# Two heads of a pair in 64 partitions each, and bias rows split by other engines, in a post-norm transformer block

## Chip, cores and metric

One Trainium2 chip, one launch on 8 cores. Each core computes 512 query tokens of one batch row: core 2b + h has half h of row b. The metric is the device time of the slowest core in microseconds. All times here are microseconds unless marked ns.

## The reference

```
qkv = x @ w_qkv.T + b_qkv                     # x: 4 x 1024 x 256, 16 heads of 16 features
scores = einsum(q / 4, k) + mask              # block sparse, blocks of 128: a block sees itself
                                              # and block 0; block 0 sees all, all see block 0
attn = softmax(scores) @ v
x = layernorm(x + attn @ w_out.T + b_out)
probs = softmax(x @ router_w + router_b)      # 64 experts, top 8, weights renormalised
routed = sum over e of cw[e] * (silu(x @ w1[e] + b1[e]) @ w2[e] + b2[e])
shared = sum over 2 of silu(x @ sw1 + sb1) @ sw2 + sb2
out = layernorm(x + routed + shared)
```

## The kernel before

All products run in float16 with each operand split into a high and a low half (`xh`, `xl` and so on), three products for one: high by high, low by high, high by low. ScalarE makes the highs, VectorE the lows.

**Inputs and projections.** SP loads the inputs in five pieces (`INPUT_LOADS`), weights `wa` and tokens `xk` in turn, then small inputs and the first two groups of expert weights. ScalarE makes eight highs (`input_high`, L472) and VectorE eight lows (`input_low`, L621) in the order of `INPUT_SPLITS`. TensorE makes six projections (`PROJECTIONS`: keys and queries of two column blocks, L892, each closed by a bias product, L908) into PSUM banks 0 to 5. ScalarE and VectorE turn them into the halves `kh`/`kl` and `qh`/`ql` (L478, L627); these last are aliased on `xk`. The bias rows (`braw`, `bpair`) hold 1344 columns: attention, output, router and shared biases. GpSimd splits them in two pieces of three operations each (`split_bias`, L418 to L422), and TensorE waits on its counter `s_bstep`. Values are projected later, in 16 half products (`half_values`) strewn between the maxima.

**Stacks.** The attention works in 4 quads (`NQ`) of 4 heads. A quad's heads are two pairs c, each of heads e = 0 and 1. So that one product of full depth gives high and low terms together, keys are copied by DMA into `ks`, three parts of 32 partitions: `kh`, `kl`, `kh`. Queries go into `qz` as `qh`, `qh`, `ql`, each head in rows of its own with zeros for the other head, so there is a `qz` column block for each e. Partitions 96 and 97 of `qz` hold the negated row maxima (high and low), against a constant `SROW` in partitions 96 to 127 of `ks`. The copies are issued by group (`STACK_GROUPS`): SP has the keys of groups 0 and 3 and the queries of 0 (e = 0), 1 and 3; GpSimd the queries of 0 (e = 1) and the keys of 1 and 2; ScalarE the queries of group 2. A group is three key copies and six query copies. Group 0 is pair 0 of quad 0 and group 1 pair 1 of quad 0.

**Maxima.** There are 12 entries a quad, m = 0 to 11: 6 for each pair c, in three kinds for e = 0 and 1. Each is two products (L980: 256 columns; L984: 384 columns in 64 output partitions), and then one reduction on VectorE (L654) of a PSUM bank. The entries use a ring of three banks (0, 1, 7). A list written out ahead, `ring_entries` with `ring_step`, says ahead of which step each entry stands: the first 24 (`MAX_LEAD`) at step 0, then 11 in every 6 steps (`MAX_RATE`). When a quad's twelve are read, an entry "rows" transposes them (L992, L994), VectorE makes high and low of them (`max_rows`, L662 to L667), and SP copies both into `qz` (L387). Further entries of the ring are "back" and "feature", which turn a finished quad's output.

**Steps.** A quad has 6 steps (`STEPS`), so there are 24: in step n TensorE makes the scores of a pair and a unit (`scores`, L1027) into one of two pairs of banks, ScalarE takes exp of both banks (L508), and on odd steps TensorE sums values (`sum_values`, L1038). The first step of a quad waits for its rows (`s_row`). From the step after the last "rows" entry on, banks 0 and 1 serve as a third pair for scores. TensorE takes everything in program order.

**After attention** come the output projection, the first layer norm, and 40 chunks of expert and shared products (L883). GpSimd splits the weights of the first six groups of chunks meanwhile (`split_group`), loading each next group itself (L414, 1 MB); ScalarE and VectorE split the last four. The gates of the experts are spread over partitions into four buffers `spread`, aliased on `ks` and `qz`.

Of the kernel before, what the change touches and what calls it, by code (L numbers as in the profile page):

```python
# [11 lines left out]
def post_ln_block_kernel(  # L12
# [56 lines left out]
    PAIR = 2 * HD  # L69
    KROWS = 3 * PAIR  # L70

# [80 lines left out]
    with ctx:  # L152
# [3 lines left out]
        def sem(name):  # L156
# [20 lines left out]
        qz = sb("qz", [128, NQ, 2, 2, Q], f16)  # L177
# [26 lines left out]
        spread = [w.bitcast(f32)[:, 4 * Q * r:4 * Q * r + 4 * Q].rearrange("p (c n) -> p c n", n=Q)  # L204
                  for w in (ks[:, :, :, :].rearrange("p q c n -> p (q c n)"),
                            qz[:, :, :, :, :].rearrange("p q c e n -> p (q c e n)")) for r in range(2)]
# [40 lines left out]
        s_bstep = sem("bias_split_steps")  # L247
# [8 lines left out]
        STACK_LOADS = [6, 6, 6, 9]  # L256
# [53 lines left out]
        VALUE_STEP, OUT_STEP = 6, 7  # L310

# [14 lines left out]
        def stack_rows(group, places):  # L326
# [3 lines left out]
            if len(quads) == 2:  # L330
                rows, quad_index = slice(64 * (q0 // 2), 64 * (q0 // 2) + 64), slice(q0, q0 + 2)
            else:
                rows, quad_index = slice(64 * (q0 // 2) + q0 % 2, 64 * (q0 // 2) + 64, 2), q0
            pair_index = slice(c0, c0 + 2) if len(pairs) == 2 else c0
            return [(slice(PAIR * r, PAIR * r + PAIR), rows, quad_index, pair_index) for r in places]

        def stack_keys(engine, group, signal):

            _, pairs = STACK_GROUPS[group]
            done = 3 * pairs[-1] + 1  # L340
            for part, places, ready in ((kh, (0, 2), s_qkh), (kl, (1,), s_qkl)):
                engine.wait_ge(ready, evicted[done])
                for to, rows, quads, pair in stack_rows(group, places):
                    engine.dma_start(ks[to, quads, pair, :], part[rows, pair, :]).then_inc(signal, 16)

        def stack_queries(engine, group, signal, heads=(0, 1)):

            quads, pairs = STACK_GROUPS[group]
            q0, c0 = quads[0], pairs[0]
            quad = slice(q0, q0 + 2) if len(quads) == 2 else q0  # L350
            pair = slice(c0, c0 + 2) if len(pairs) == 2 else c0
            done = 3 * pairs[-1] + 2
            for part, places, ready in ((qh, (0, 1), s_qkh), (ql, (2,), s_qkl)):
                engine.wait_ge(ready, evicted[done])
                for e in heads:
                    first = 64 * (q0 // 2) + 32 * e
                    rows = slice(first, first + 32) if len(quads) == 2 else slice(first + q0 % 2, first + 32, 2)
                    for r in places:
                        to = slice(PAIR * r + HD * e, PAIR * r + HD * e + HD)
                        engine.dma_start(qz[to, quad, pair, e, :], part[rows, pair, :]).then_inc(signal, 16)  # L360

        @block.sync
        def _(sp):
# [48 lines left out]
        def _(pool):  # L412
# [3 lines left out]
            def split_bias(cols, n):  # L416

                pool.tensor_scalar(braw[:, cols], braw[:, cols], SW, 1.0, ALU.mult, ALU.mult).then_inc(s_bstep, 1)  # L418
                pool.wait_ge(s_bstep, 3 * n + 1)
                pool.tensor_scalar(bpair[:, cols], braw[:, cols], 1.0, 1.0, ALU.mult, ALU.mult).then_inc(s_bstep, 1)  # L420
                pool.wait_ge(s_bstep, 3 * n + 2)
                pool.tensor_tensor(bpair[64:128, cols], braw[64:128, cols], bpair[64:128, cols], ALU.subtract)\  # L422
                    .then_inc(s_bstep, 1)
                pool.wait_ge(s_bstep, 3 * n + 3)


            pool.memset(ks[KROWS:128, :, :, :].rearrange("p q c n -> p (q c n)").bitcast(f32), SROW_PAIR)\
# [40 lines left out]
        def _(act):  # L468
# [24 lines left out]
            values(0)  # L493
            stack_queries(act, 2, s_stk[2])
# [112 lines left out]
        def _(dve):  # L607
# [8 lines left out]
            dve.memset(qz[:, :, :, :, :].rearrange("p q c e n -> p (q c e n)").bitcast(f32), 0.0).then_inc(s_qzero, 1)  # L616
# [27 lines left out]
            def maximum(q, m, r):  # L644
# [3 lines left out]
                pos = 2 * c + e  # L648
# [223 lines left out]
        def _(pe):  # L872
# [62 lines left out]
            pe.wait_ge(s_bstep, 3)  # L935
# [7 lines left out]
            def half_values(j):  # L943

                t = j // 2
                if j == 0:
                    pe.wait_ge(s_low, VALUE_STEP + 1)
                    pe.wait_ge(s_init, SETUP_DVE)
# [18 lines left out]

            def maxima(q, m, r):
                c, kind, e = m // 6, m % 6 // 2, m % 2
# [5 lines left out]
                bank = ring_slot(r)  # L975
                if kind < 2:
                    for t in range(2 * kind, 2 * kind + 2):

                        keys = ks[:, q, c, :].rearrange("p (b n) -> p b n", n=TB)[:, 0:t + 2:t + 1, :]
                        last = pe.matmul(ps[:, bank, 256 * (t % 2):256 * (t % 2) + 256],  # L980
                                         qz[:, q, c, e, TB * t:TB * t + TB], keys, start=True, stop=True)
                else:
                    for j in range(2):
# [336 lines left out]
```

## Time and profile before

| | us |
|---|---|
| median of 3 runs | 203.42 (203.24 to 204.94) |
| profiled execution | 203.74 |
| its longest span, core 2 | 201.9 |
| shortest span, core 5 | 193.4 |
| TensorE busy, of the span | 180.5 (89%) |
| VectorE / ScalarE / GpSimd busy | 126.4 / 106.9 / 75.0 |

A span runs from a core's first instruction to its last. The profiled execution's own time is 1.84 longer than its longest span. Busy times are sums over the whole span and say nothing about one stage. Ends of matmuls are modelled and their durations overlap, so merged rows ("x4") are read from first start to last end.

### The profile page before, as it was taken

What the parts mean: (1) busy time and instruction counts of PE and PEld (TensorE: products, weight loads), DVE (VectorE), ACT (ScalarE), POOL (GpSimd) and SP (SyncE); (2) the same over time, 40 slices, a digit from 0 to 9 for tenths busy, and PEclk for the clock granted to TensorE, in tenths of its full rate; (3) what the DMA queues carried; (4) which work ended last, traced back from release to release, by engine and by line L of the source; (5) the groups of instructions that cost most, each with busy time, mean ns of one, the idle gap of its engine ahead of it and who ended that gap; (6) DMA issues with size and microseconds to landing.
All of it is one profiled execution on the core that took longest, in us unless ns stands there. A gap on an engine that the chain in (4) does not pass through costs nothing.

```text
span 201.9 us, 4187 instructions; the slowest of 8 cores (193.4 to 201.9 us)
## 1 busy us (share of the span) xinstructions
PE 180.5 (89%) x1700; PEld 118.6 (59%) x1700; DVE 126.4 (63%) x243; ACT 106.9 (53%) x167; POOL 75.0 (37%) x100
## 2 busy tenths in 40 slices
PE   4889659899979399889999999999999999999990
PEld 1244636445656266768666766666656666666680
DVE  6699469998775301566744546787779554444474
ACT  3265311175738275459955656776667444444442
POOL 8195999999999999700000000000000000000000
PEclk9999999999999859999999999999999999999999
DMA  4997569565050505050001899974846200000003
GB/s 80 257 347 223 108 152 131 57 210 213 1 212 5 209 3 208 3 208 3 0 0 29 163 211 213 211 245 172 162 86 156 52 3 0 0 0 3 0 0 104
DMA packets 8698, 22.42 MB, mean 111 GB/s; under 512 B 1524, under 2 KB 3060, under 8 KB 7400
## 3 DMA queue, kind: packets, MB, share of 16 engines
q1 hardware_dynamic: 7192, 15.04, 33.0%
q0 software_dynamic: 1200, 6.93, 10.0%
q8 instruction: 13, 0.21, 0.5%
q10 hardware_dynamic: 288, 0.20, 0.5%
q14 instruction: 5, 0.04, 0.1%
HBM read 19.11 MB, written 0.66 MB: 98 GB/s over the span
## 4 chain that ended last, share of the span: by engine, by line
PE 63%; DVE 15%; DMA 13%; SPq 3%; ACT 2%; issue 1%; DVEq 0%; ACTq 0%
PE ps L883 53%; DMA qz<-mrl 8%; DVE mx L654 5%; DMA xk<-x_keys 4%; PE ps L1027 4%; PE ps L1038 3%; DVE xl L621 2%; DVE wal L621 2%; SPq L360 2%; DMA qz<-xk 2%; DVE gx L654 1%; DVE kl L627 1%; PE ps L1178 1%; SPq L387 1%; ACT L535 1%
## 5 line engine op out<-in xcount | busy, mean ns | idle before, releaser
L883 PE MATMUL ps<-gh,probs 128*128 128x256 f16 x320 | 54.4, 273 | 0.0
L883 PE MATMUL ps<-xh,gh 128*128 128x512 f16 (+1 forms) x172 | 47.8, 364 | 0.7 <-ACT xh L520 0.7
L551 ACT ACTIVATE wa<-ps,bcol 128x512 f32<-128x512 f32 x40 | 27.3, 686 | 34.5 <-PE ps L883 34.5
L883 PE MATMUL ps<-gl,probs 128*128 128x256 f16 x160 | 43.6, 273 | 0.0
L883 PEld LDWEIGHTS ps<-gh,probs 128*128 128x128 f16 x320 | 31.3, 98 | 11.3
L508 ACT ACTIVATE probs<-ps 128x1024 f32<-128x1024 f32 (+1 forms) x24 | 21.9, 951 | 16.1 <-PE ps L1027 16.0
L454 POOL TENSOR_TENSOR gl<-graw,gh 128x512 f16<-128x512 f32 x24 | 27.0, 1148 | 0.0
L883 PE MATMUL ps<-xh,gl 128*128 128x512 f16 (+1 forms) x86 | 24.3, 364 | 0.0
L654 DVE TENSOR_REDUCE mx<-ps 128x2 f32<-128x512 f32 x32 | 20.2, 677 | 6.3 <-PE ps L980 6.3
L883 PEld LDWEIGHTS ps<-xh,gh 128*128 128x128 f16 x172 | 16.6, 98 | 11.2 <-ACT xh L520 1.2
L769 DVE TENSOR_TENSOR probs<-xk,probs 128x512 f16<-128x512 f32 x32 | 21.9, 684 | 0.1
L562 ACT ACTIVATE probs<-xk 128x512 f16<-128x512 f32 x32 | 19.9, 623 | 2.8 <-DVE xk L764 2.8
L764 DVE TENSOR_TENSOR xk<-wa,qz 128x512 f32<-128x512 f32 x16 | 11.1, 691 | 14.4 <-ACT wa L551 14.4
L1027 PE MATMUL ps<-qz,ks 128*128 128x64 f16 (+2 forms) x176 | 14.7, 234 | 4.5 <-DMA qz<-mrl 4.3
L883 PEld LDWEIGHTS ps<-gl,probs 128*128 128x128 f16 x160 | 15.7, 98 | 1.8
L980 PE MATMUL ps<-ks,qz 128*128 128x256 f16 x64 | 11.2, 275 | 4.1 <-DMA qz<-xk 1.7
L446 POOL TENSOR_SCALAR graw<-graw 128x512 f32<-128x512 f32 x24 | 14.2, 618 | 0.3
L449 POOL TENSOR_SCALAR gh<-graw 128x512 f16<-128x512 f32 x24 | 14.1, 611 | 0.0
L883 PEld LDWEIGHTS ps<-xh,gl 128*128 128x128 f16 x86 | 8.4, 98 | 8.8
L1027 PEld LDWEIGHTS ps<-qz,ks 128*128 128x128 f16 x176 | 9.4, 103 | 7.1 <-DMA qz<-mrl 5.5
L1038 PE MATMUL ps<-probs,vs 128*17 128x64 f32 (+2 forms) x352 | 12.9, 289 | 0.3 <-ACT probs L508 0.3
L764 DVE TENSOR_TENSOR xk<-wa,ps 128x512 f32<-128x512 f32 x8 | 5.5, 688 | 11.9 <-PE ps L1178 11.9
(152 smaller groups left out, 254.1 us busy)
## 6 DMA issues: line engine op xcount, KB each, us to landing
graw<-w_ffn POOLq DMA_DIRECT2D x6, 1024.0 KB, 5.7
graw<-w_ffn SPq DMA_DIRECT2D x4, 1024.0 KB, 9.2
qz<-gate_rows SPq DMA_DIRECT2D x8, 512.0 KB, 7.4
ks<-gate_rows SPq DMA_DIRECT2D x4, 512.0 KB, 14.5
xk<-x_keys SPq DMA_DIRECT2D x2, 512.0 KB, 7.8
wa<-w_attn SPq DMA_DIRECT2D x2, 256.0 KB, 5.2
wa<-w_attn SPq DMA_DIRECT2D x1, 512.0 KB, 7.2
ks<-kh SPq DMA_DIRECT2D x2, 256.0 KB, 5.0
```

Of the source, the lines that this page charges most:

```text
L446: pool.tensor_scalar(src[:, cols], src[:, cols], SW, 1.0, ALU.mult, ALU.mult).then_inc(s_split, 1)
L449: pool.tensor_scalar(high[:, cols], src[:, cols], 1.0, 1.0, ALU.mult, ALU.mult).then_inc(s_split, 1)
L454: pool.tensor_tensor(low[:, cols], src[:, cols], high[:, cols], ALU.subtract).then_inc(s_split, 1)
L508: act.activation(probs[unit % 2][:, 2 * c:2 * c + 2, 0:w], ps[:, score_bank(n, 0):score_bank(n, 0) + 2, 0:w], ACT.Exp, scale=HD**-0.5 / SQ ...
L551: act.activation(hs[c % 4], ps[:, c % U_BANKS, :], ACT.Silu, bias=bcol[:, c:c + 1], scale=1.0 / (SX * SW)).then_inc(s_silu, 1)
L562: act.activation(hh[c % 4], hc[c % 4], ACT.Copy).then_inc(s_hh, 1)
L654: dve.reduce_max(dst, src, axis=AX.X).then_inc(s_free, 1)
L764: dve.tensor_tensor(hc[c % 4], hs[c % 4], gates, ALU.mult).then_inc(s_hc, 1)
L769: dve.tensor_tensor(hl[c % 4], hc[c % 4], hh[c % 4], ALU.subtract).then_inc(s_hl, 1)
L883: last = pe.matmul(dst, s, m, start=start and n == 0, stop=stop and n == len(terms) - 1, skip_group_check=skip)
L1027: last = pe.matmul(ps[:, score_bank(n, e), dst:dst + w], ks[:, q, c, TB * i:TB * i + TB], qz[:, q, c, e, src:src + w], start=True, stop=True)
L1038: last = pe.matmul(ps[32 * g:32 * g + HD + 1, SUMS, dst:dst + w], vs[:, i, 4 * q + g, :], probs[unit % 2][:, g, src:src + w], start=u == 0 ...
```

## The change

- `ks` and `qs` (formerly `qz`) have one layout: head e of a pair has 64 partitions (`HEAD_ROWS`), and in them each feature has 4 (`PARTS`): three parts and one for the row maxima. Part r of feature i of head e is partition 64 e + 4 i + r. `qs` has no column block for each e and half the size. A stack of queries is three copies for six, to every fourth partition; the row copies go to two partitions each, 64 apart. `ks` is filled with the constant in whole, `qs` with zeros.
- Scores and maxima are products of 64 rows, the two heads in turn into two banks. The maxima of both heads are issued together, so the ring list has pairs: 12 pairs ahead, then 6 pairs in 6 steps. The "rows" entry stands at the same place in the ring, but by the list the row sets of quads 1, 2 and 3 come at steps 1, 7 and 13, before at 2, 8 and 15. The third pair of score banks is thus used from step 14 on, before from 16.
- GpSimd's `split_bias` is gone. ScalarE makes the bias highs in two pieces of 512 and 832 columns (ahead of the seventh and after the eighth input high), VectorE the lows on partitions 64 to 127 (after the sixth input low, and after the third of the six `qk_low`). The small lows move behind it.
- SP issues the copies for the keys of group 0, the queries of 1, the keys and queries of 3; GpSimd the queries of 0 and keys of 1 and 2, and starts its weight split only when VectorE's setup lows are done; ScalarE the queries of 2.
- The fourth spread buffer is a tensor of its own.

```diff
@@ -66,17 +66,16 @@
-    PAIR = 2 * HD
-    KROWS = 3 * PAIR
+    PARTS = 4
+    HEAD_ROWS = PARTS * HD
 
     UNITS = 3
     STEPS = 2 * UNITS
     MAXIMA = 12
-    MAX_RATE = 11
+    MAX_RATE = 6
 
-    MAX_LEAD = 24
-    ROWS_LAG = 2
+    MAX_LEAD = 12
...
@@ -111,11 +110,11 @@
-        for m in range(first, min(last, NQ * MAXIMA + ROWS_LAG)):
-            if m < NQ * MAXIMA:
-                ring_entries.append(("max", m // MAXIMA, m % MAXIMA))
+        for m in range(2 * first, min(2 * last, NQ * MAXIMA + 2), 2):
+            for e in range(2 * (m < NQ * MAXIMA)):
+                ring_entries.append(("max", m // MAXIMA, m % MAXIMA + e))
                 ring_step.append(n)
-            if m >= MAXIMA and m % MAXIMA == ROWS_LAG - 1:
+            if m >= MAXIMA and m % MAXIMA == 0:
...
@@ -323,41 +325,25 @@
+            for part, places, ready, done in parts:
+                engine.wait_ge(ready, evicted[3 * pairs[-1] + done])
+                for r in places:
+                    engine.dma_start(stacks[r:128:PARTS, quad, pair, :], part[rows, pair, :]).then_inc(signal, 16)
 
         def stack_keys(engine, group, signal):
+            stack(engine, group, ks, ((kh, (0, 2), s_qkh, 1), (kl, (1,), s_qkl, 1)), signal)
+
+        def stack_queries(engine, group, signal):
+            stack(engine, group, qs, ((qh, (0, 1), s_qkh, 2), (ql, (2,), s_qkl, 2)), signal)
...
@@ -374,9 +360,9 @@
+            sp.wait_ge(s_pool, 1)
             stack_keys(sp, 0, s_stk[0])
             sp.wait_ge(s_qzero, 1)
-            stack_queries(sp, 0, s_stk[0], (0,))
             stack_queries(sp, 1, s_stk[1])
             stack_keys(sp, 3, s_stk[3])
             stack_queries(sp, 3, s_stk[3])
@@ -384,7 +370,8 @@
                 for j, part in enumerate((mrh, mrl[:, :])):
-                    sp.dma_start(qz[KROWS + j:KROWS + j + 1, q, :, :, :], part).then_inc(s_row[q], 16)
+                    row = PARTS * (j + 1) - 1
+                    sp.dma_start(qs[row:128:HEAD_ROWS, q, :, :], part).then_inc(s_row[q], 16)
...
@@ -432,9 +408,6 @@
-            pool.wait_ge(s_blo, 2 * 16)
-            split_bias(slice(0, B_OUT), 0)
-            split_bias(slice(B_OUT, BW), 1)
@@ -458,9 +431,12 @@
-            stack_queries(pool, 0, s_key[0], (1,))
+            stack_queries(pool, 0, s_key[0])
             for group in range(1, len(STACK_GROUPS) - 1):
                 stack_keys(pool, group, s_key[group])
+            pool.wait_ge(s_low, OUT_STEP + 1)
+            pool.wait_ge(s_blow, len(BIAS_SPLITS))
+            pool.wait_ge(s_sml, 2)
@@ -483,14 +459,23 @@
+            def bias_high(n):
+                act.wait_ge(s_blo, 2 * 16)
+                cols = BIAS_SPLITS[n]
+                act.activation(bpair[:, cols], braw[:, cols], ACT.Copy, scale=SW).then_inc(s_bhigh, 1)
+
             for step in range(OUT_STEP + 1):
+                if step == VALUE_STEP:
+                    bias_high(0)
                 input_high(step)
+            bias_high(1)
@@ -634,10 +619,22 @@
-            for step in range(OUT_STEP + 1):
+            for step in range(VALUE_STEP):
                 input_low(step)
+            bias_low(0)
+            for step in range(VALUE_STEP, OUT_STEP + 1):
+                input_low(step)
+            for n in range(3):
+                qk_low(n)
+            bias_low(1)
             small_lows()
-            for n in range(6):
+            for n in range(3, 6):
                 qk_low(n)
...
@@ -965,25 +963,31 @@
+                banks = [ring_slot(r), ring_slot(r + 1)]
+                for j in range(2):
+                    for e in range(2):
+                        head = head_rows(e)
+                        if kind < 2:
+                            t = 2 * kind + j
+                            keys = ks[head, q, c, :].rearrange("p (b n) -> p b n", n=TB)[:, 0:t + 2:t + 1, :]
+                            last = pe.matmul(ps[:, banks[e], 256 * j:256 * j + 256],
+                                             qs[head, q, c, TB * t:TB * t + TB], keys, start=True, stop=True)
+                        else:
+                            last = pe.matmul(ps[64 * j:64 * j + 64, banks[e], 0:384], qs[head, q, c, 0:HALF],
+                                             ks[head, q, c, 256 + 384 * j:640 + 384 * j], start=True, stop=True)
+                        if j == 1:
+                            last.then_inc(s_ring, 1)
@@ -1024,8 +1028,8 @@
                     for e in range(2):
-                        last = pe.matmul(ps[:, score_bank(n, e), dst:dst + w], ks[:, q, c, TB * i:TB * i + TB],
-                                         qz[:, q, c, e, src:src + w], start=True, stop=True)
+                        last = pe.matmul(ps[:, score_bank(n, e), dst:dst + w], ks[head_rows(e), q, c, TB * i:TB * i + TB],
+                                         qs[head_rows(e), q, c, src:src + w], start=True, stop=True)
```

## Rows read from the trace of the kernel before

**Rows 1.** Spans and granted TensorE clock of three cores.
```profile
core 0: 200.9 us, clock 0.968
...
core 2: 201.9 us, clock 0.983
...
core 5: 193.4 us, clock 0.987
```
**Rows 2.** The page's chain that ended last, core 2, by line.
```profile
PE ps L883 53%; DMA qz<-mrl 8%; DVE mx L654 5%; DMA xk<-x_keys 4%; PE ps L1027 4%; PE ps L1038 3%; DVE xl L621 2%; DVE wal L621 2%; SPq L360 2%; DMA qz<-xk 2%; DVE gx L654 1%; DVE kl L627 1%; PE ps L1178 1%; SPq L387 1%; ACT L535 1%
```
**Rows 3.** Timeline of core 2, inputs and projections: start, length, engine, line, tiles, count.
```profile
7.42 0.63 DVE L621 SCALAR_TENSOR_TENSOR wal<-wa,wah 128x512 f16<-128x512 f32 x1
...
11.61 1.96 POOL L422 TENSOR_TENSOR bpair<-braw,bpair 64x768 f16<-64x768 f32 x1
...
11.98 2.13 DVE L621 SCALAR_TENSOR_TENSOR wal<-wa,wah 128x512 f16<-128x512 f32 x1
...
13.06 1.15 ACT L472 ACTIVATE wah<-wa 128x512 f16<-128x512 f32 x2 [0.73 <-DMA wa<-w_attn]
...
21.99 0.67 DVE L627 SCALAR_TENSOR_TENSOR xk<-ps,xk 128x512 f16<-128x512 f32 x1
```
**Rows 4.** Waits of core 2: who waited for whom, total, times, longest.
```profile
PEld ps L892 <- DVE xl L621: 2.5, 4, 1.1
```
**Rows 5.** Timeline of core 2, copies and maxima; in brackets idle time and its releaser.
```profile
20.88 6.90 SPq L360 DMA_DIRECT2D qz<-xk  x9
...
25.19 2.48 DVE L654 TENSOR_REDUCE mx<-ps 128x2 f32<-128x512 f32 x4 [2.53 <-PE ps L980]
...
30.53 2.48 DVE L654 TENSOR_REDUCE mx<-ps 128x2 f32<-128x512 f32 x4 [1.93 <-PE ps L980]
...
40.01 0.35 PE L984 MATMUL ps<-ks,qz 128*64 128x384 f16 x2 [0.24 <-DVE mx L654]
...
40.89 0.38 PE L980 MATMUL ps<-ks,qz 128*128 128x256 f16 x2
```
**Rows 6.** Chain that ended last, core 2, in order of time: start, length, what.
```profile
27.00 3.06 DMA qz<-xk
...
54.31 5.25 DMA qz<-mrl
...
63.48 0.36 DVE ps L662
...
65.03 5.34 DMA qz<-mrl
```
**Rows 7.** The same chain on core 0.
```profile
7.86 7.24 DMA wa<-w_attn
...
30.38 2.48 DVE mx L654 x4
```
**Rows 8.** Timeline of ScalarE, core 5: first exp, first of quad 2, last two.
```profile
39.55 2.89 ACT L508 ACTIVATE probs<-ps 128x1024 f32<-128x1024 f32 x3 [1.88 <-PE ps L1027]
...
57.15 1.94 ACT L508 ACTIVATE probs<-ps 128x1024 f32<-128x1024 f32 x2 [1.17 <-PE ps L1027]
...
69.26 1.51 ACT L508 ACTIVATE probs<-ps 128x768 f32<-128x768 f32 x2 [0.34 <-PE ps L1027]
```
**Rows 9.** Timeline of ScalarE, core 2: first and last exps.
```profile
41.09 2.95 ACT L508 ACTIVATE probs<-ps 128x1024 f32<-128x1024 f32 x3 [1.72 <-PE ps L1027]
...
77.78 1.51 ACT L508 ACTIVATE probs<-ps 128x768 f32<-128x768 f32 x2 [1.12 <-PE ps L1027]
```
**Rows 10.** Timeline of ScalarE, core 0: first and last exps.
```profile
44.59 1.02 ACT L508 ACTIVATE probs<-ps 128x1024 f32<-128x1024 f32 x1 [5.38 <-PE ps L1027]
...
76.77 1.51 ACT L508 ACTIVATE probs<-ps 128x768 f32<-128x768 f32 x2 [0.33 <-PE ps L1027]
```
**Rows 11.** Timeline of GpSimd, core 2: one of six loads of expert weights.
```profile
54.15 0.61 POOL L414 DMA_DIRECT2D graw<-w_ffn  x1 [0.30 <-POOL gl L454]
```
**Rows 12.** One stretch of core 0: busy time of each engine, then granted clock, DMA share, GB/s.
```profile
36.00:49.00 13.00, 8.93 (x63) 5.00 (x64) 8.64 (x17) 3.62 (x5) 12.25 (x19) 0.74 0.47 167
```

More of the change, by code:

```diff
@@ L176, in post_ln_block_kernel @@
         ks = sb("ks", [128, NQ, 2, L], f16)
-        qz = sb("qz", [128, NQ, 2, 2, Q], f16)
+        qs = sb("qs", [128, NQ, 2, Q], f16)
+        last_spread = sb("last_spread", [128, 4 * Q])
         cwt = sb("cwt", [128, Q], f16)[:, :]
@@ L203, in post_ln_block_kernel @@
         oacc = [braw[:, Q * r:Q * r + Q] for r in range(2)]
-        spread = [w.bitcast(f32)[:, 4 * Q * r:4 * Q * r + 4 * Q].rearrange("p (c n) -> p c n", n=Q)
-                  for w in (ks[:, :, :, :].rearrange("p q c n -> p (q c n)"),
-                            qz[:, :, :, :, :].rearrange("p q c e n -> p (q c e n)")) for r in range(2)]
+        ksf, qsf = (w.bitcast(f32) for w in (ks[:, :, :, :].rearrange("p q c n -> p (q c n)"),
+                                             qs[:, :, :, :].rearrange("p q c n -> p (q c n)")))
+        spread = [w.rearrange("p (c n) -> p c n", n=Q)
+                  for w in (ksf[:, 0:4 * Q], ksf[:, 4 * Q:8 * Q], qsf, last_spread[:, :])]
         gate_t = probs[0][0:E, 0, :]
@@ L246, in post_ln_block_kernel @@
         s_pool = sem("pool_setup_steps")
[L247 removed]
+        s_bhigh, s_blow = sem("bias_high"), sem("bias_low")
         s_split = sem("ffn_weight_split_steps")
@@ L255, in post_ln_block_kernel @@
         s_qkh, s_qkl, s_v = sem("qk_high"), sem("qk_low"), sem("values_ready")
-        STACK_LOADS = [6, 6, 6, 9]
+        STACK_LOADS = [3, 3, 3, 6]
         POOL_LOADS = [3, 3, 3, 0]
@@ L310, in post_ln_block_kernel @@
         VALUE_STEP, OUT_STEP = 6, 7
+        BIAS_SPLITS = [slice(0, 2 * D), slice(2 * D, BW)]
         SPLIT_CHUNK = 9
@@ L324, in input_parts, with stack @@
             return s_in[load], scale, *(w[:, k, cols] for w in tiles)
-        def stack_rows(group, places):
+        def stack(engine, group, stacks, parts, signal):
             quads, pairs = STACK_GROUPS[group]
@@ L330, in stack_rows @@
             if len(quads) == 2:
-                rows, quad_index = slice(64 * (q0 // 2), 64 * (q0 // 2) + 64), slice(q0, q0 + 2)
+                rows, quad = slice(64 * (q0 // 2), 64 * (q0 // 2) + 64), slice(q0, q0 + 2)
             else:
-                rows, quad_index = slice(64 * (q0 // 2) + q0 % 2, 64 * (q0 // 2) + 64, 2), q0
-            pair_index = slice(c0, c0 + 2) if len(pairs) == 2 else c0
-            return [(slice(PAIR * r, PAIR * r + PAIR), rows, quad_index, pair_index) for r in places]
@@ L337, in stack_keys @@
-        def stack_keys(engine, group, signal):
[L339 to L360, printed above, removed]
@@ new lines, in stack @@
+                rows, quad = slice(64 * (q0 // 2) + q0 % 2, 64 * (q0 // 2) + 64, 2), q0
+            pair = slice(c0, c0 + 2) if len(pairs) == 2 else c0
+            for part, places, ready, done in parts:
+                engine.wait_ge(ready, evicted[3 * pairs[-1] + done])
+                for r in places:
+                    engine.dma_start(stacks[r:128:PARTS, quad, pair, :], part[rows, pair, :]).then_inc(signal, 16)
+        def stack_keys(engine, group, signal):
+            stack(engine, group, ks, ((kh, (0, 2), s_qkh, 1), (kl, (1,), s_qkl, 1)), signal)
@@ L493, in _ @@
             values(0)
+            act.wait_ge(s_qzero, 1)
             stack_queries(act, 2, s_stk[2])
@@ L635, in small_lows, with bias_low @@
                     .then_inc(s_sml, 1)
-            for step in range(OUT_STEP + 1):
-                input_low(step)
+            def bias_low(n):
+                cols = BIAS_SPLITS[n]
+                dve.wait_ge(s_bhigh, n + 1)
+                dve.scalar_tensor_tensor(bpair[HALF:128, cols], braw[HALF:128, cols], SW, bpair[HALF:128, cols],
+                                         ALU.mult, ALU.subtract).then_inc(s_blow, 1)
+            for step in range(VALUE_STEP):
+                input_low(step)
+            bias_low(0)
[4 more added lines that the diff above has]
+            bias_low(1)
             small_lows()
-            for n in range(6):
+            for n in range(3, 6):
                 qk_low(n)
@@ L647, in maximum @@
                 bank = ring_bank[r]
-                pos = 2 * c + e
+                pos = 2 * e + c
                 if kind < 2:
@@ L934, in _ @@
             projection(0, 1, ((0, 1),))
-            pe.wait_ge(s_bstep, 3)
+            pe.wait_ge(s_blow, 1)
             pe.wait_ge(s_init, 1)
@@ L947, in half_values @@
                     pe.wait_ge(s_low, VALUE_STEP + 1)
+                    pe.wait_ge(s_blow, 2)
                     pe.wait_ge(s_init, SETUP_DVE)
@@ L966, in ring_slot, with head_rows @@
                 return ring_bank[r]
+            def head_rows(e):
+                return slice(HEAD_ROWS * e, HEAD_ROWS * e + HEAD_ROWS)
             def maxima(q, m, r):
-                c, kind, e = m // 6, m % 6 // 2, m % 2
+                c, kind = m // 6, m % 6 // 2
                 if m == 0 or q == 0 and m == MAXIMA // 2:
@@ L974, in maxima @@
                         pe.wait_ge(s_key[group], 16 * POOL_LOADS[group])
[L975 to L983, printed above, removed]
-                        last = pe.matmul(ps[64 * j:64 * j + 64, bank, 0:384], qz[:, q, c, e, 0:HALF],
-                                         ks[:, q, c, 256 + 384 * j:640 + 384 * j], start=True, stop=True)
-                last.then_inc(s_ring, 1)
+                banks = [ring_slot(r), ring_slot(r + 1)]
[12 more added lines that the diff above has]
+                            last.then_inc(s_ring, 1)
             def rows(q, r):
@@ L1078, in _ @@
                     if kind == "max":
-                        maxima(q, m, r)
-                        values_after(q * MAXIMA + m + 1)
+                        if m % 2 == 0:
+                            maxima(q, m, r)
+                            values_after(q * MAXIMA + m + 2)
                     elif kind == "rows":
```

13 lines of the change are left out of this document (2 added, 11 removed).

## Prediction, made before the changed kernel was run

> **What bounds the kernel now.** I read the cores first: core 2 is the slowest at 201.9 us, core 0 has 200.9, and core 5 stands at 193.4 with the same program [rows 1]. Then the chain that ended last, in shares and in order of time. 53% of it is one line of TensorE products, nearly all of it the expert stage after attention [rows 2]. The change does not touch that stage. From the end of the last exp (79.29 on core 2, 78.28 on core 0 [rows 9, 10]) to the end of the span both cores need 122.6 us. So the question is when the last exp ends.
>
> Ahead of it there are three stages. (1) Inputs and projections. VectorE's low halves are on the chain. One of 512 columns took 0.63 at 7.42, while GpSimd computed nothing; the one at 11.98 took 2.13, and over most of it lies GpSimd's subtraction of bias rows, 1.96 from 11.61 [rows 3]. (2) Copies of keys and queries into `ks` and `qz`, and the first 24 maxima. The first six start at 25.19, and VectorE then stands still 1.93 until the copies for the second pair of heads are in: SP issued nine query copies in a row for 6.90 us [rows 5]. (3) The four quads. Before a quad's scores its maxima go as rows through SP into `qz`. On core 2 such a copy ends the wait ahead of each of quads 1, 2 and 3; the last two stand on the chain with 5.25 and 5.34 [rows 6]. Core 5 hardly waits: from its first exp (39.55) to its last (70.78) are 31.2 us, against 38.2 on core 2 (41.09 to 79.29) [rows 8, 9]. It shows what the quads cost without row waits, and what a kernel that loses them can win.
>
> **The change, part by part.**
> *Bias rows.* GpSimd's six operations leave. ScalarE gets a 512-column and an 832-column high, by its 0.6 for 512 [rows 3] about 0.6 and 0.9. The first fits ahead of the load that lands at 13.06, where ScalarE was idle 0.73; the second stands between the last weight high and the six evictions. VectorE gets two lows, 0.63 and 832/512 × 0.63 = 1.0, and its seven contended lows fall back to 0.63 as nothing runs on GpSimd. They no longer follow each other but ScalarE's highs: the last ends at 14.9 (13.06 + 1.15 + 0.63). TensorE waited 2.5 us in four places for these lows [rows 4]; the first is bound by the data, so I take 1.5 off and put its last projection at 19.4. The last query high then ends at 20.0, and VectorE, whose third low follows the third high and ends at 18.1, does bias (1.0), two small lows (an estimate of 0.5 by their columns) and three more of 0.6: 21.45 for core 2, where it was 22.66 [rows 3]. The third low releases the first query copies.
> A core whose last weight load is late gains less. On core 0 it lands at 15.10 [rows 7]: ScalarE needs 1.15, 0.9 and some 0.5 (the two small highs), so its evictions start at 17.6, the third low ends at 20.0, and after 1.5 of bias and small lows and three more lows VectorE is done at 23.4. Here the split costs time that GpSimd had hidden.
> *Memsets.* `ks` is now filled in whole, on 128 partitions for 32, with the same columns; `qs` has half of `qz`'s. Both lie before 8 us, ten ahead of the first copy: nothing. GpSimd's weight split now waits for VectorE's setup lows, but on every core these end before GpSimd has issued its key copies: nothing either, and if it were late by 1 or 2 us, the first expert group is read some 40 us after its split. Should GpSimd's extra copies be slow, the cost is under 1 us.
> *Copies.* Each query stack is 3 copies for 6. SP has 12 for 21, ScalarE 3 for 6, GpSimd the same number. The copies for the second pair were last issued at 27.0 and landed at 30.06, 3.1 later [rows 5, 6]; now SP issues one copy after VectorE's last low. Core 2: 21.45 + 0.6 + 3.1 = 25.1. The first six maxima need the third low plus the same issue and landing and six half-value products, 21.7; they run 22.1 to 25.5 (3.4 us as before). So VectorE restarts at 25.6 instead of 30.53: 4.9 saved. Core 0: 23.4 + 3.7 = 27.1 against first maxima ending at 27.8: restart 27.8 instead of 30.38 [rows 7]: 2.6 saved. Stepped destinations (every fourth partition) are not in this trace: zero, or up to 1 us either way.
> *Maxima in pairs.* VectorE reads them one after the other, 0.62 each [rows 5], as before. A pair takes two of three banks; it is filled while VectorE reads the second half of the last pair (0.6), and two rounds of 256 columns took 0.38 even in series. From the restart to the first exp core 2 needed 10.56 (30.53 to 41.09 [rows 5, 9]); I add 0.5 for bubbles (bounds 0 and 2).
> *64-row products.* No row shows row halves side by side. The nearest are column halves: two products of 384 columns in 64 output partitions each took 0.35 together, where two of 256 in the full array took 0.38 [rows 5]; in series the former would be the longer ones. So I count halves as concurrent: scores and maxima, 5632 columns each and quad, together 4.7 us at 2.4 GHz, fall to half. Bounds: nothing, and 2.3 a quad. On core 5 quads 0 and 1 took 17.6 us (39.55 to 57.15 [rows 8]), TensorE being nearly full. VectorE is next: 24 maxima of 0.6 and 0.5, two row sets of 1 and a normalization are 16.3. Then quads 2 and 3, 13.6 before (57.15 to 70.78), are ScalarE's: 12 exps and two copies, 1.94 for two of the wide ones and 1.51 for the last two [rows 8], about 6.2 a quad; with start-ups 13.2. Sum 29.5 for 31.2.
> *Order.* By the lists in the code the row sets move from steps 2, 8 and 15 to 1, 7 and 13; the quads that need them start at 6, 12 and 18. A set needs 1.55 on VectorE and for SP's first issue (63.48 to 65.03) and 5.3 in the second copy [rows 6], 6.9. Five steps of 1.4 in quads 0 and 1 (16.3 over 12) about cover it; five of 1.1 in quad 2 leave 1 us and more, less the start-up counted above. The copy at 54.31 met a 1 MB weight load that GpSimd had issued at 54.15 [rows 6, 11]. The loads move by 1 to 2 us and the copies by more, so collisions become less regular; I keep 1.0 for all of it (bounds 0 and 4).
>
> **The sum.** Core 2: 201.9 − 4.9 + 0.5 − (38.2 − 30.5) = 189.8. Core 0: 27.8 + 10.56 + 0.5 + 30.5 = 69.4 for the last exp, + 122.6 = 192.0. The slowest core is then one with a late load. Around the span lie 203.74 − 201.9 = 1.84, and the median of the three runs is 0.3 below that execution: 192.0 + 1.5 = 193.5.
>
> **Two rules of the Trainium skill weighed against this.** GpSimd's split of the first six expert groups ends in the low eighties (an estimate: the split of group 2 ends with the load at 54.15 [rows 11], and the stretch of a group, from the work before it, is about 10), while the expert stage would begin near 78; VectorE's low halves there read two SBUF inputs. On core 5 all this begins 8.5 us sooner than on core 2 and takes no longer: 70.78 + 122.6 is its span of 193.4 [rows 1, 8]. So I count nothing. "SBUF — State Buffer", section "SBUF: two separate sides", says that such operations lock each other out for a whole instruction; by it the slowdown of rows 3 would come back for some 4 us and cost up to 4, and core 5 speaks against that.
>
> **Rivals.**
> (a) The halves don't run side by side, or turning between full and half array costs time. For it: no row halves in the trace; against it: the column halves. The quads cost core 5's 31.2 again, plus some 0.1 at about 20 turns that are not hidden: 193.5 + 1.7 + 2 = 197. "TensorEngine Tiling (Array Packing)", section "Tiling Modes", says that a change of mode drains the engine; no row here prices that.
> (b) TensorE falls to its lower clock level between 24 and 40, as half of its maxima work is gone and it waits for VectorE. Core 0 had a granted clock of 0.74 from 36 to 49 [rows 12] and reached its first exp 14.2 us after the restart, not 10.56. Part of that is a row copy. 193.5 + 3.7 = 197.2.
> (c) The row copies stay last. They now write two partitions for one; at 3 us more each they would put 2.5 into three quads: 201.
> (d) Slower than before: the lower level holds through all of attention, since short products with waits keep the engine idle. Core 0's factor 14.2/10.56 = 1.35 on the 41.6 us from restart to last exp is 14.5: 208. It decides from a stretch of 24% on (9.9 of 41.6).
> (e) Better: late loads are no later than core 2's, and no row wait is left: 190.
>
> **Chances.** Forecast (191.5 to 196) 0.5; (a) 0.12; (b) 0.17; (c) 0.09; (d) 0.04; (e) 0.08. Range 189 to 198.5, which takes in all but (c) and (d). A measurement of this kernel tells about 1%. Faster by over 1% 0.92, within 1% 0.04, slower 0.04.
>
> **What would show it.** VectorE's lows at 0.63 from 9 to 16 us; first maxima near 22 to 24 and no stop at the second pair; paired score products of 512 columns ending within 0.02 of each other; row sets one and two steps earlier; first to last exp near 30 us; clock at the upper level throughout; 122.6 us from there to the end. The forecast is wrong if copies to stepped partitions land later, if pairs leave VectorE idle, or if the expert stage stretches under GpSimd's split.

## The result, and the profile of the changed kernel

Slower: 217.62 us against 204.13 in alternate runs on one chip, six executions (216.21 to 225.94) and four (203.24 to 204.94); ratio 1.066, 95% interval 1.051 to 1.080. The forecast was 193.5, in a range of 189 to 198.5.

The cores come first, as in [rows 1]. These are all eight in the profiled execution, which took 217.18.

```profile
core 0: 215.4 us, clock 0.831
core 1: 214.5 us, clock 0.831
core 2: 200.3 us, clock 0.949
core 3: 192.7 us, clock 0.979
core 4: 196.2 us, clock 0.969
core 5: 195.6 us, clock 0.971
core 6: 195.1 us, clock 0.969
core 7: 193.5 us, clock 0.970
```

Two cores are 14 and 15 us longer than the slowest of the other six, and their mean granted clock is 0.83. The page of core 0 shows when, in 40 slices of 5.4 us, clock in tenths:

```profile
PEclk9998768555888888888888888888888899999997
```

The steps of the granted clock on core 0 are 1.0, then 0.81 from 13.4 us (0.81 × 2.4 GHz = 1.95), the lower level of 1.2 GHz (0.5) from 25.5 to 28.9 and from 39.1 to 52.8, again 0.81 to 173.3, then 1.0. Core 1 goes to 0.81 at 13.6 and leaves it at 173.5. Cores 2 to 7 are at 1.0 apart from stretches at 0.5, and no core of the profile before has 0.81. In the five other executions 2, 4, 4, 6 and 8 cores had a mean of 0.80 to 0.85; never none.

What 0.81 costs in the expert stage is read from one 20 us window (length; busy and count of PE, PEld, DVE, ACT, POOL; granted clock; DMA share; GB/s). Core 0:

```profile
100.00:120.00 20.00, 20.00 (x118) 12.76 (x117) 6.98 (x11) 8.69 (x15) 0.00 (x0) 0.81 0.42 84
```

and core 3 in the same window:

```profile
100.00:120.00 20.00, 20.00 (x137) 13.25 (x136) 10.19 (x17) 11.30 (x19) 0.00 (x0) 1.00 0.97 207
```

118 products for 137 (0.86); TensorE is called busy all the time in both, so the busy share hides it. From core 0's page, the products of the expert stage:

```profile
L880 PE MATMUL ps<-gh,probs 128*128 128x256 f16 x320 | 60.3, 292 | 0.0
L880 PE MATMUL ps<-xh,gh 128*128 128x512 f16 (+1 forms) x172 | 53.5, 402 | 0.7 <-ACT xh L505 0.7
```

The first group took 273 ns each before and 292 now, as a mean. In the window above one took 306 ns, and after 176 us, at 1.0 again, 273. On core 3 the last exp ends at 70.05 and the span 122.6 later, as before. On core 0 it ends at 77.20 and the span 138.2 later: 15.6 us, the whole difference to the forecast tail.

Now the stages ahead of it, on core 3, which was at 1.0 until 37.9. These lines of VectorE's timeline are the counterpart of [rows 3] and [rows 5]:

```profile
10.52 1.29 DVE L606 SCALAR_TENSOR_TENSOR xl<-xk,xh 128x512 f16<-128x512 f32 x2 [1.10 <-ACT xh L448]
...
14.04 1.29 DVE L606 SCALAR_TENSOR_TENSOR wal<-wa,wah 128x512 f16<-128x512 f32 x2 [1.50 <-ACT wah L448]
...
18.25 1.02 DVE L625 SCALAR_TENSOR_TENSOR bpair<-braw,bpair 64x832 f16<-64x832 f32 x1
...
22.32 2.48 DVE L651 TENSOR_REDUCE mx<-ps 128x2 f32<-128x512 f32 x4 [0.59 <-PE ps L984]
...
25.95 2.54 DVE L651 TENSOR_REDUCE mx<-ps 128x2 f32<-128x512 f32 x4 [0.18 <-PE ps L984]
```

Lows are 0.65 each, the maxima begin at 22.32, and of the stop of 1.93 at the second pair 0.18 is left. The exps of core 3, first and last, are the counterpart of [rows 8 to 10]:

```profile
36.79 1.02 ACT L493 ACTIVATE probs<-ps 128x1024 f32<-128x1024 f32 x1 [1.50 <-PE ps L1031]
...
68.54 1.51 ACT L493 ACTIVATE probs<-ps 128x768 f32<-128x768 f32 x2 [0.27 <-PE ps L1031]
```

And its scores by TensorE, a pair of 512 columns and a set of 20:

```profile
46.61 0.39 PE L1031 MATMUL ps<-qs,ks 64*128 64x512 f16 x2
...
64.90 0.63 PE L1031 MATMUL ps<-qs,ks 64*128 64x128 f16 x20
```

The same two on core 5 before:

```profile
48.04 0.60 PE L1027 MATMUL ps<-qz,ks 128*128 128x512 f16 x2
...
65.78 1.08 PE L1027 MATMUL ps<-qz,ks 128*128 128x128 f16 x20
```

A pair now takes what one product took: the row halves do run side by side.

What differs ahead of 13 us is TensorE's stretch of projections. Before, on core 0 (start, length; in brackets idle time and its releaser):

```profile
9.96 0.39 PE L892 MATMUL ps<-xl,wah 128*128 128x512 f16 x1
11.20 0.39 PE L892 MATMUL ps<-xl,wah 128*128 128x512 f16 x1 [0.84 <-DVE xl L621]
```

After, on core 0, the same two products are one merged row without a stop:

```profile
10.40 0.59 PE L889 MATMUL ps<-xl,wah 128*128 128x512 f16 x2
```

### The profile page after: what moved, and what is told of

The parts are those of the page before. It is cut to its first block, busy times and chain, and to the rows that moved or that the text cites. A ratio compares the mean times of both kernels' runs of the same rounds, so it can differ in the third digit from the quotient of the medians.

```text
span 215.4 us, 4196 instructions; the slowest of 8 cores (192.7 to 215.4 us)
## 1 busy us (share of the span) xinstructions
PE 196.5 (91%) x1700; PEld 121.6 (56%) x1700; DVE 123.4 (57%) x245; ACT 108.3 (50%) x169; POOL 67.4 (31%) x94
## 4 chain that ended last, share of the span: by engine, by line
PE 72%; DVE 10%; DMA 8%; issue 4%; ACT 3%; SPq 2%; POOL 1%; DVEq 0%; ACTq 0%; POOLq 0%
PE ps L880 58%; DVE mx L651 5%; PE ps L1042 4%; DMA wa<-w_attn 3%; PE ps L984 3%; DMA qs<-mrl 2%; DMA qs<-xk 2%; PE ps L987 1%; DVE gx L651 1%; PE ps L1031 1%; PE ps L1182 1%; PE ps L1133 1%; POOL qs L340 1%; DVE braw L593 1%; ACT probs L493 1%
## 5 line engine op out<-in xcount | busy, mean ns | idle before, releaser
L880 PE MATMUL ps<-gh,probs 128*128 128x256 f16 x320 | 60.3, 292 | 0.0
L880 PE MATMUL ps<-xh,gh 128*128 128x512 f16 (+1 forms) x172 | 53.5, 402 | 0.7 <-ACT xh L505 0.7
L880 PE MATMUL ps<-gl,probs 128*128 128x256 f16 x160 | 46.7, 292 | 0.0
L880 PEld LDWEIGHTS ps<-gh,probs 128*128 128x128 f16 x320 | 33.4, 104 | 14.6 <-issue 7.4
L493 ACT ACTIVATE probs<-ps 128x1024 f32<-128x1024 f32 (+1 forms) x24 | 22.2, 954 | 14.9 <-PE ps L1031 14.9
L880 PE MATMUL ps<-xh,gl 128*128 128x512 f16 (+1 forms) x86 | 27.2, 402 | 0.0
L1042 PE MATMUL ps<-probs,vs 128*17 128x64 f32 (+2 forms) x352 | 15.2, 323 | 1.0 <-ACT braw L501 0.8
L761 DVE TENSOR_TENSOR xk<-wa,ps 128x512 f32<-128x512 f32 x8 | 5.5, 688 | 17.6 <-PE ps L1182 17.6
L419 POOL TENSOR_SCALAR graw<-graw 128x512 f32<-128x512 f32 x24 | 14.1, 617 | 0.6 <-DMA graw<-w_ffn 0.4
L422 POOL TENSOR_SCALAR gh<-graw 128x512 f16<-128x512 f32 x24 | 14.1, 609 | 0.0
L984 PE MATMUL ps<-ks,qs 64*128 64x256 f16 x64 | 8.0, 337 | 4.5 <-DVE mx L651 3.0
L761 DVE TENSOR_TENSOR xk<-wa,last_spread 128x512 f32<-128x512 f32 x8 | 5.5, 692 | 10.3 <-ACT wa L536 10.3
L1031 PE MATMUL ps<-qs,ks 64*128 64x64 f16 (+2 forms) x176 | 10.2, 251 | 1.1 <-DMA qs<-mrl 0.9
L761 DVE TENSOR_TENSOR xk<-wa,ks 128x512 f32<-128x512 f32 x8 | 5.5, 692 | 9.5 <-ACT wa L536 9.5
```

The costliest lines, as they stand in the source:

```text
L419: pool.tensor_scalar(src[:, cols], src[:, cols], SW, 1.0, ALU.mult, ALU.mult).then_inc(s_split, 1)
L422: pool.tensor_scalar(high[:, cols], src[:, cols], 1.0, 1.0, ALU.mult, ALU.mult).then_inc(s_split, 1)
L493: act.activation(probs[unit % 2][:, 2 * c:2 * c + 2, 0:w], ps[:, score_bank(n, 0):score_bank(n, 0) + 2, 0:w], ACT.Exp, scale=HD**-0.5 / SQ ...
L761: dve.tensor_tensor(hc[c % 4], hs[c % 4], gates, ALU.mult).then_inc(s_hc, 1)
L880: last = pe.matmul(dst, s, m, start=start and n == 0, stop=stop and n == len(terms) - 1, skip_group_check=skip)
L984: last = pe.matmul(ps[:, banks[e], 256 * j:256 * j + 256], qs[head, q, c, TB * t:TB * t + TB], keys, start=True, stop=True)
```

## The experiments

Below, "fell" counts executions in which at least two cores had a mean granted clock of 0.80 to 0.87 (no other core was under 0.92); "unfallen" are the others. The kernel before ran 56 times beside these experiments and fell twice (220.87 and 220.94, two cores each); its unfallen times were 202.7 to 206.3. The changed kernel fell 6 times in 6. In every profile that has it, 0.81 began between 12.4 and 14.1 us, on two neighbouring cores or several such pairs (0 and 1, 2 and 3, ...), and ended between 172 and 176. From start to end it lasted 159.6 to 162.2 on each of the 14 cores that have it in a profile.

The runs used four chips: e1 to e4 share one, e5 to e8 a second, e9 to e12 a third, e13 to e15 a fourth. The kernel before fell once in 25 on the second, once in 17 on the fourth, and in none of 7 on each of the other two.

**e1: the changed kernel, GpSimd splits the bias rows again.**

```diff
+            pool.wait_ge(s_blo, 2 * 16)
+            split_bias(slice(0, B_OUT), 0)
+            split_bias(slice(B_OUT, BW), 1)
...
-                if step == VALUE_STEP:
-                    bias_high(0)
-            bias_low(0)
```

> The changed kernel with one part undone: GpSimd splits the bias rows again, as before the change. In the changed kernel's profile cores 0 and 1 run at a granted clock of 0.81 from 13.4 us on, in the middle of the projections, and keep it through the expert stage. Theory P (the projections, no longer held up by contended lows, are too dense and bring the clock down): the clock stays at 0.97 or more on average on all cores, and the time is 194 to 198 us. Theory R (the pairs of 64-row products bring it down): cores at 0.83 as in the changed kernel, 216 to 219 us.

200.37 (196.85 to 217.95); fell 2 of 6, so undoing the part takes away most falls but not all; none was expected. Unfallen 0.969 of before (0.960 to 0.979).

**e2: the kernel before with only the bias rows moved.**

```diff
-            split_bias(slice(0, B_OUT), 0)
-            split_bias(slice(B_OUT, BW), 1)
...
+                if step == VALUE_STEP:
+                    bias_high(0)
+            bias_low(0)
```

> The kernel before with this one part of the change: bias rows split by ScalarE and VectorE. Theory P: several cores fall to 0.81 near 13 us in most executions and the time is 216 to 222 us. Theory R: no core falls, lows are faster and the time is 200 to 203 us.

220.76 (202.96 to 222.61); fell 3 of 4, on 4, 4 and 2 cores. One part alone turns the kernel before into the slow one. Its page (core 6) has the clock of the changed kernel, without the stacks, the order or the 64-row products:

```profile
PEclk9998876868888888888888888888888899999999
```

The one unfallen execution, 202.96, is 1.0 below the median before and close to its lowest (203.14): that is all we saw of what this part gains.

**e3: the changed kernel, scores and maxima over all 128 rows.**

```diff
-                return slice(HEAD_ROWS * e, HEAD_ROWS * e + HEAD_ROWS)
+                return slice(0, 128)
```

> The changed kernel with every score and maximum product over all 128 rows (so each holds the sum of both heads, and the maxima enter at half weight): layout, copies, order and bias split as changed. Theory P: cores at 0.81 as in the changed kernel, 216 to 220 us. Theory R: no core at 0.81, TensorE has 2.3 us more a quad, 195 to 199 us.

219.65; fell 5 of 6, so the 64-row products are not the cause. Four of its cores (4 to 7) ran the quads at 1.0. From first to last exp core 4 needed 35.5 and the three others 34.1. Core 6, first and last:

```profile
40.25 1.02 ACT L493 ACTIVATE probs<-ps 128x1024 f32<-128x1024 f32 x1 [2.00 <-PE ps L1031]
...
72.87 1.51 ACT L493 ACTIVATE probs<-ps 128x768 f32<-128x768 f32 x2 [0.34 <-PE ps L1031]
```

**e4: 4 warm-up products for 16. e10: 10.** These products of ones run on TensorE ahead of the inputs.

```diff
-        WARM_UPS = 16
+        WARM_UPS = 4
```

> The changed kernel with 4 warm-up products for 16, so TensorE does less ahead of the projections. Theory P: if the work ahead counts, fewer cores or none fall to 0.81, 193 to 200 us; if only the projections count, as the changed kernel. Theory R: as the changed kernel, 216 to 219 us.

> The changed kernel with 10 warm-up products for 16. With 4 nothing fell, but the upper level came late on some cores. Theory W (the warm-up and the projections together are the stretch that matters): few falls, 197 to 201 us. If 4 helped only because the first products ran at the lower level: falls as in the changed kernel, 216 to 219 us.

Four: 200.82 (198.71 to 203.95), fell 0 of 4; the upper level came only at 10.9 to 15.5 us. Ten: 209.93 (199.54 to 218.52), fell 3 of 6. With 16 it is 6 of 6. TensorE was busy for all of 9 to 14 us on six cores of e4, so the busy share there does not decide alone. What ran at the upper level, and how early, may; that was not tested apart.

**e8: the kernel before with 24 warm-ups**, the counterpart:

> The kernel before with 24 warm-up products for 16 and nothing of the change: TensorE has no gap between them and the projections, which then run dense on data long there, to about 15 us. Theory P: several cores fall to 0.81 between 13 and 16 us in some executions and those take 216 to 222 us. If it is something else of the change, none falls: 203 to 206 us.

203.47, fell 1 of 10: a miss. More warm-ups ahead of slow lows do not make the kernel before fall more often than its 2 in 56 by anything that ten executions can show.

**e5, e6: the changed kernel, TensorE held in the projections. e7: held later.**

```diff
+            pe.wait_ge(s_low, 5)      # e6: 4
             for n in range(2, len(PROJECTIONS)):
...
                 if j == 0:
+                    pe.wait_ge(s_qkl, 5)      # e7 alone, ahead of the first value product
```

> The changed kernel with one wait more: TensorE holds its projections 2 to 5 of the first half of the features until VectorE's fifth input low is done (about 1.5 us of idle near 11 us, as the contended lows gave before). Theory P (the clock falls by dense products of several cores at once, before 14 us): no or few executions with cores at 0.81, 195 to 199 us. If density there does not count, as the changed kernel, 216 to 219 us.

> The same with a shorter hold, until the fourth low (0 to 0.6 us). Theory P in a graded form: some executions fall, some do not, so times on both sides, 195 to 199 and 216 to 219 us. Were any wait at that place enough, none falls.

> Control: the changed kernel with a hold of like length (1 to 2 us) after the projections, ahead of the first value product at about 19 us. Theory P: it comes too late, cores still fall to 0.81 at 13 to 14 us, 216 to 220 us. If only the total of idle time counts, no fall, 195 to 199 us.

e5 203.27, fell 3 of 10; e6 203.93, 3 of 10; e7 218.93, 6 of 6. The hold in e5, core 0:

```profile
11.20 0.20 PE L889 MATMUL ps<-xh,wah 128*128 128x64 f16 x1 [1.51 <-DVE xl L606]
```

A stop of TensorE ahead of 13 us takes most falls away, one after it (2.2 and 4.6 long on the two cores that fell in the profile) none. Unfallen e5 and e6 take 202.6 and 203.6, not the 195 to 199 expected: on e5's slowest core the hold lasted 3.82, and e6's slowest was at 0.5 from 42.9 to 53.2 and from 70.2 to 77.1.

**e9: the changed kernel, GpSimd does its six old operations on scratch data.** ScalarE and VectorE keep the real bias rows.

```diff
+            idle_split(slice(0, B_OUT), 0)
+            idle_split(slice(B_OUT, BW), 1)
```

> The changed kernel with GpSimd doing the six operations of the old bias split again, at the same time and of the same sizes, but on scratch columns that nothing reads; ScalarE and VectorE split the bias rows as changed. It brings back only the slower lows of VectorE. Theory P (what matters is that the lows are slow and TensorE waits for them between 9 and 14 us): falls to 0.81 become rare, 0 to 2 of 6, undisturbed executions at 197 to 202 us. Rival Q (who splits the rows, or the two ScalarE operations, matters): falls in nearly every execution, 216 to 220 us.

201.07 (199.74 to 201.38), fell 0 of 4. On the same chip e10, with fast lows and ten warm-ups, fell 3 of 6; the changed kernel itself was not run there. Who computes the bias rows is thus not what counts, as far as four executions can say; that GpSimd runs beside VectorE is. On core 0 the lows are slow again and TensorE's stop is back:

```profile
11.58 1.55 DVE L625 SCALAR_TENSOR_TENSOR wal<-wa,wah 128x512 f16<-128x512 f32 x1 [0.50 <-ACT wah L467]
```

```profile
11.13 0.39 PE L908 MATMUL ps<-xl,wah 128*128 128x512 f16 x1 [0.84 <-DVE xl L625]
```

**e13: the kernel before, without that stop but with slow lows.** The first products take highs in place of lows.

```diff
-                    pe.matmul(ps[:, n, dst], (wah, wal)[a][:, k, ...], (xh, xl)[b][:, k, tokens],
+                    pe.matmul(ps[:, n, dst], (wah, wal)[a * k][:, k, ...], (xh, xl)[b * k][:, k, tokens],
...
-            pe.wait_ge(s_low, 1)
```

> The kernel before, whose products of the first half of the features read the highs in place of the lows (so the results are not the reference's), and whose TensorE therefore has no waits for lows there. VectorE's lows stay contended and slow. Theory P (dense TensorE products on real data before 14 us): 3 or more executions of 6 with cores at 0.81, 216 to 221 us. Theory V (VectorE and ScalarE at full pace beside TensorE are needed): none or one falls, 202 to 205 us.

204.76, fell 3 of 10. One window of core 0, columns as above: TensorE and VectorE are full, GpSimd nearly.

```profile
9.00:14.00 5.00, 5.00 (x36) 2.43 (x34) 5.00 (x5) 1.15 (x2) 4.75 (x4) 1.00 0.97 203
```

TensorE was full like this on cores 0 and 1; on the six others it was busy 3.68 to 4.91 of the 5 us. Three in ten is more than two in 56 and less than six in six. Packing TensorE looks like a part of it, though the run also changes the operands. Nor is the fullest core the one that falls: in the changed kernel's profile TensorE was busy 4.87 and 4.47 of these 5 us on cores 0 and 1, which fell, and 5.00 on cores 3 and 7, which did not. The rest may lie in what ScalarE and VectorE do beside it, or in when.

**e11, e12: e1 with a second zeroing on VectorE ahead of the lows, and with an extra maximum product.**

```diff
+            dve.memset(last_spread[:, :], 0.0).then_inc(s_qzero, 1)      # e11, e14
...
-                for j in range(2):
+                for j in (0, 0, 1):      # e12
```

> GpSimd splits the bias rows, and VectorE's zeroing ahead of the first low is as long as before the change (a second memset of 2048 columns). Theory P: the 2 falls in 6 of the kernel with GpSimd's bias split came from a first low 1.8 us earlier, so none or one falls here, 197 to 201 us. If the 64-row products or the order have a share of their own, 2 or more of 6 fall.

> GpSimd splits the bias rows, and the first product of each maxima pair is issued twice into the same columns (results unchanged), so TensorE is busier where the clock fell to its lower level (0.5 of full, 38 to 51 us in the changed kernel). If that level costs what rival (b) of the prediction says (2 to 4 us), no such stretch shows and undisturbed executions take 194 to 197 us, against 199.5 for their median without it. If TensorE's time there is hidden by VectorE anyway: 198 to 201 us. Falls to 0.81: as the kernel with GpSimd's bias split if the projections alone decide, more if this stage counts.

e11: 199.16 (197.1 to 200.21), fell 0 of 4, ratio 0.967 (0.958 to 0.975). e12: fell 2 of 4; unfallen 198.78 and 200.72. In its profile the stretch at 0.5 near 40 us is gone on three cores and 3.4 or 6.8 long on the others, but the two unfallen times are no better than e1's (median 199.5).

**e14: the zeroing added to the changed kernel itself. e15: e11 again**, on one chip.

> The changed kernel, bias rows split by ScalarE and VectorE, with VectorE's zeroing ahead of the first low as long as before the change. If that alone took the falls away in the kernel with GpSimd's split: 3 or fewer of 6 fall. If the bias split decides and the zeroing adds little: 5 or 6 of 6 fall, 216 to 220 us.

> The best version so far again, in more executions: GpSimd's bias split and the long zeroing, the rest as changed. Theory P: 0 or 1 fall in about 8, median 198 to 200.5 us, 2 to 3% faster than before. If the four executions without a fall were luck at the rate of 4 in 10 that the two kernels with the short zeroing had: 3 of 8 fall.

e14: 216.88, fell 6 of 6. e15: 199.1 (197.95 to 201.46), fell 0 of 6, ratio 0.974 (0.969 to 0.979). These two ran in turn on one chip and differ in the bias split alone: 6 of 6 against 0 of 6. That is the plainest evidence for the bias rows here. The zeroing does not help where the lows are fast. With GpSimd's split it may: 0 of 10 with it, 4 of 10 without (e1, e12). The kernel of e15 beats the kernel before and the changed one; its slowest core in the profile:

```profile
core 3: 197.3 us, clock 0.947
```

## Why the prediction was wrong

The step that failed is the bias rows, with the tail of 122.6 that the sum then added unchanged. The prediction counted fast lows as a gain of 1 to 1.5 us and nothing else. The lows did become fast, and TensorE's stop at 10 us did go. But with them the granted clock went to 0.81 at 13 us and stayed there through the expert stage, which the change does not touch: 138.2 for 122.6 on core 0, on some core in every execution. e2 shows that this part suffices (3 of 4), e14 and e15 that undoing it takes the falls away (6 of 6, 0 of 6; without the longer zeroing, in e1, 2 of 6 are left), and e9 that undoing only its effect on VectorE does too (0 of 4). The prediction fixed the tail from a profile in which every core ran that stage at 1.0, and never asked what that clock depends on.

None of the rivals was this. (d), the only one on the slow side, had a clock, but the lower level in attention through too little work; what came is a third value, 0.81, with denser work, and in the projections, at 13 us. The Trainium skill, in "TensorE: Matmul & The Clock Gate", section "Part 1: The HAM clock gate", describes a peak-current limiter that takes the whole die to 13/16 of the clock once three of its cores run dense matmuls, and holds it while the load lasts. 13/16 is the 0.81 seen here. But eight cores ran the expert stage at 1.0 in the profiles of the kernel before and of e15, two cores of a die fell alone, and it ended at 173 us with TensorE still full; by the rule alone both kernels would be at 0.81 in that stage, and the change still faster.

By the other steps, on cores at 1.0:

- *Inputs and copies (right).* VectorE's last input low ended at 15.3 on core 3 (forecast 14.9). Restart at the second pair was forecast for 25.6 to 27.8 and came at 25.95 on core 3, 27.65 on core 4; 28.70 on core 0, at 0.81. Stepped destinations cost nothing to see: three copies for a query stack landed in 3.4 (median on core 3).
- *Maxima bubble (right).* Core 3 needed 10.84 from restart to first exp, forecast 11.06.
- *64-row products (concurrency right, the size of the gain wrong).* Halves run side by side: 0.39 for 0.60. Yet first to last exp was 33.3 on core 3. Rival (b) is part of it: core 3 was at 0.5 from 37.9 to 44.7. The rest is seen on cores that stayed at 1.0 through attention. They needed 31.2 to 32.5 (31.25 on core 5 of e4, 31.3 on core 7 of e15), forecast 29.5. Three windows of that core 5 (quads 0 and 1 in two parts, then 2 and 3), columns as above:

```profile
39.91:49.00 9.09, 6.24 (x119) 3.37 (x119) 8.11 (x17) 5.82 (x7) 8.76 (x13) 1.00 0.58 219
49.00:58.11 9.11, 7.63 (x165) 4.37 (x165) 8.10 (x17) 6.00 (x8) 8.78 (x13) 1.00 0.33 118
58.11:71.16 13.05, 10.75 (x277) 6.65 (x275) 4.36 (x11) 11.76 (x14) 12.72 (x17) 1.00 0.23 84
```

  Quads 2 and 3 took 13.05 (forecast 13.2, right). Quads 0 and 1 took 18.2, forecast 16.3. VectorE was busy 16.2 of it, the forecast's floor (14.8 before, as the new list reads 24 maxima there where the old one read 22), but stood idle for 2.0, which the forecast had put at nothing, most of it in gaps of 0.2 and 0.6 that a maximum product ended (2.8 idle before, with TensorE full). TensorE went from 17.0 busy of 17.6 on core 5 before to 13.9 of 18.2: its saved time did not shorten the stage. The gaps fit a ring of three banks filled by pairs of two, which was not tested. This is the row from e4's VectorE that says so:

```profile
45.65 2.54 DVE L651 TENSOR_REDUCE mx<-ps 128x2 f32<-128x512 f32 x4 [0.61 <-PE ps L984]
```

  Against e3's 34.1 the half arrays still save 2.9. But e3 has products over all rows as the kernel before, and that needed 31.2 on core 5: so the new layout, copies and order of maxima cost 2.9 there, and the halves gave this back.
- *Order (right).* Row copies end 0.9 us of TensorE's waits on core 0's page, 4.3 on core 2's before; the forecast kept 1.0.
- *Tail (right at 1.0, and wrong where it counts).* 122.65 on core 3, 122.7 on core 4.

So where no core falls, the rest of the change is faster than before, but by less than forecast: e11 and e15, with GpSimd's bias split, have medians of 199.2 and 199.1, not 193.5. (The changed kernel itself was never seen unfallen.) On e15's slowest core, 3, the restart came at 28.5 (forecast 27.8), the first exp 11.6 later (11.06), the last exp ended 34.5 after that (30.5), and the end came 122.7 later (122.6): a span of 197.3 for 192.0. The term that was mis-sized most is the quads, 4.0 of these 5.3. Core 7 of the same execution, at 1.0 throughout attention, needed 31.3, or 0.8 over the forecast; the 3.1 more on core 3 go with its lower level from 36.3 to 53.4. Rival (b), with its price of 3.7, was the better forecast for such executions.

What stays open: why fast lows and not TensorE's density alone bring the 0.81 (e13), why it takes neighbouring cores together, and what ends it. The near-constant length of 160 us speaks for a time set at its start rather than for the work: cores 4 and 5 of e7 ended their exps 3.3 apart (76.25 and 79.53), and the 0.81 lasted 159.7 on both. A kernel with the bias rows on GpSimd and TensorE's stop removed by other means than e13's was not tried.

## What to carry to other kernels

Ask of every edit that packs an engine whether it changes the granted clock, not only what it frees; a stage far behind the edit can pay, and the busy share will not show it, so count instructions in a window. Run such a change several times and read each core's clock, as one undisturbed core says nothing about the slowest. When one engine's work is halved, the next bound and the buffers between them are the forecast: here VectorE with its gaps, and the new order, took back what the half arrays had saved.

## What the hardware showed that was not expected

- A granted clock of 0.81 that starts at 12.4 to 14.1 us, on pairs of neighbouring cores, and lasts to 172 to 176 us, with 1.0 afterwards under the same load. In the expert stage it costs 14% of the products in a window, and on the 14 cores that have it in a profile the tail behind the last exp was 137.7 to 138.9 for 122.6.
- It depends on the engines beside TensorE: with 16 warm-ups, fast lows and no early hold 26 of 28 executions fell (the changed kernel, e2, e3, e7, e14), and 0 of 4 when GpSimd's scratch work slowed the lows (e9).
- Products of ones ahead of the inputs count: 4, 10 and 16 of them gave 0 of 4, 3 of 6 and 6 of 6.
- Beside GpSimd's scratch work a low of 512 columns took 1.55 (e9), alone 0.65. "SBUF — State Buffer", section "SBUF: two separate sides", in the Trainium skill, has the two engines lock each other out; the trace agrees. That slower lows went with a clock that stayed up was the surprise.
- Two 64-row products in different halves took 0.39 where two full ones took 0.60, and 20 short ones 0.63 for 1.08.
